# Attention pooling and normalising shared out anew between VectorE and ScalarE, with two banks for the transposes

### Which function is being tuned?

```python
attn_in = tanh(einsum('bsd,da->bsa', x, W1) + b1)
scores  = einsum('bsa,a->bs', attn_in, v)
p       = softmax(where(mask, scores[:, None, :], -1e30))
pooled  = einsum('bjl,bld->bjd', p, x) / cnt[..., None]
ms      = mean(pooled * pooled, axis=-1, keepdims=True)
h       = pooled * rsqrt(ms + eps)              # each expert: silu((h * rw) @ W1) @ W2
gates   = softmax(pooled @ router_w)            # top 2 of 14, renormalised
x       = x + routed_experts + shared_experts
```

### Which lines change?

ScalarE squares two of the four batches of a quarter and VectorE the other two. The separate normalising multiply is gone: ScalarE forms the high part as pooled times scale, and VectorE the residual as pooled times scale minus high part, both batch by batch. The transposes alternate between two PSUM banks, the even quarters are copied by ScalarE and the odd ones by VectorE, and the router multiplications follow two quarters behind. ScalarE's weight roundings from number 2 on stand behind this stretch; those from 8 on stand behind the first routing's exponentials.

```diff
@@ TensorE
             def hidden_T(q):
                 pe.wait_ge(s_hlo, q + 1)
-                if q >= 1:
-                    pe.wait_ge(s_hT, q)
+                if q >= 2:
+                    pe.wait_ge(s_hT[q % 2], q // 2)
...
-                        mm = pe.transpose(bank16(4)[:, (k * QB + j) * P:(k * QB + j + 1) * P],
+                        mm = pe.transpose(bank16(4 - q % 2)[:, (k * QB + j) * P:(k * QB + j + 1) * P],
...
             for q in range(NQ):
                 hidden_T(q)
-                if q >= 1:
-                    logits(q - 1)
+                if q >= 2:
+                    logits(q - 2)
+            logits(NQ - 2)
             logits(NQ - 1)
@@ ScalarE
-                for j in range(QB):
+                for j in range(2, QB):
                     b = QB * q + j
                     ins = nc.scalar.activation(squares_out[:, j * D:j * D + D], pooled[:, b, :], ACT.Square,
                                                accum_out=ssq[:, b:b + 1])
...
             def hidden_hi(q):
-                act.wait_ge(s_h0, q + 1)
-                nc.scalar.copy(hl[:, QB * q:QB * q + QB, 0:D], pooled[:, QB * q:QB * q + QB, :]).then_inc(s_hhi, 1)
+                act.wait_ge(s_h0, 1)
+                for b in range(QB * q, QB * q + QB):
+                    ins = nc.scalar.mul(hl[:, b, 0:D], pooled[:, b, :], rr[:, b:b + 1])
+                ins.then_inc(s_hhi, 1)
+
+            def copy_hT(q):
+                act.wait_ge(s_hTp, q + 1)
+                nc.scalar.copy(hT[:, :, q * QB * P:(q + 1) * QB * P],
+                               bank16(4 - q % 2).rearrange("p (k t) -> p k t", k=2)).then_inc(s_hT[q % 2], 1)
...
             for q in range(NQ):
                 hidden_hi(q)
-                split0(q + 2)
-            route_act(0, 0)
-            for i in range(NQ + 2, E0):
+                if q >= 2 and q % 2 == 0:
+                    copy_hT(q - 2)
+            copy_hT(NQ - 2)
+            for i in range(2, E0):
+                if i == 8:
+                    route_act(0, 0)
                 split0(i)
@@ VectorE
+            def squares(q):
+                dve.wait_ge(s_pooled, q + 1)
+                for j in range(2):
+                    b = QB * q + j
+                    ins = v.scalar_tensor_tensor(squares_out[:, j * D:j * D + D], pooled[:, b, :], 1.0, pooled[:, b, :],
+                                                 ALU.mult, ALU.mult, accum_out=ssq[:, b:b + 1])
+                link(ins)
...
-            def normalise(q):
-                bs = slice(QB * q, QB * q + QB)
-                v.tensor_tensor(pooled[:, bs, :], pooled[:, bs, :],
-                                rr[:, bs].unsqueeze(2).broadcast_to([P, QB, D]), ALU.mult).then_inc(s_h0, 1)
...
             def hidden_lo(q):
                 dve.wait_ge(s_hhi, q + 1)
-                v.tensor_tensor(hl[:, bs, D:2 * D], pooled[:, bs, :], hl[:, bs, 0:D],
-                                ALU.subtract).then_inc(s_hlo, 1)
+                for b in range(QB * q, QB * q + QB):
+                    ins = v.scalar_tensor_tensor(hl[:, b, D:2 * D], pooled[:, b, :], rr[:, b:b + 1], hl[:, b, 0:D],
+                                                 ALU.mult, ALU.subtract)
+                ins.then_inc(s_hlo, 1)
...
             pool_divide(1)
+            squares(0)
             masks(5)
             pool_divide(2)
+            squares(1)
...
             for q in range(5, NQ):
                 pool_divide(q)
+                squares(q - 1)
+            squares(NQ - 1)
             split0(0)
             split0(1)
             rms_scale()
-            normalise(0)
-            normalise(1)
             for q in range(NQ):
                 hidden_lo(q)
-                if q + 2 < NQ:
-                    normalise(q + 2)
-                if q >= 1:
+                if q >= 2 and q % 2 == 0:
                     copy_hT(q - 1)
             copy_hT(NQ - 1)
             route(0, 0)
```

More of the change, by code:

```diff
@@ L270, in build @@
         s_pool = sem("s_pool"); s_pooled = sem("s_pooled"); s_ssq = sem("s_ssq"); s_sqrt = sem("s_sqrt")
-        s_h0 = sem("s_h0"); s_hhi = sem("s_hhi"); s_hlo = sem("s_hlo"); s_hTp = sem("s_hTp"); s_hT = sem("s_hT")
+        s_h0 = sem("s_h0"); s_hhi = sem("s_hhi"); s_hlo = sem("s_hlo"); s_hTp = sem("s_hTp"); s_hT = [sem("s_hT_even"), sem("s_hT_odd")]
         s_lg = [sem("s_lg0"), sem("s_lg1")]; s_diff = [sem("s_diff0"), sem("s_diff1")]
@@ L554, in logits @@
             def logits(q):
-                pe.wait_ge(s_hT, q + 1)
+                pe.wait_ge(s_hT[q % 2], q // 2 + 1)
                 for j in range(QB):
@@ L1127, in copy_hT @@
                 v.tensor_copy(hT[:, :, q * QB * P:(q + 1) * QB * P],
-                              bank16(4).rearrange("p (k t) -> p k t", k=2)).then_inc(s_hT, 1)
+                              bank16(4 - q % 2).rearrange("p (k t) -> p k t", k=2)).then_inc(s_hT[q % 2], 1)
             def route(l, g):
@@ L1220, in rms_scale @@
                 dve.wait_ge(s_sqrt, 1)
-                link(v.reciprocal(rr[:, :], sq[:, :]))
-            def normalise(q):
-                bs = slice(QB * q, QB * q + QB)
-                v.tensor_tensor(pooled[:, bs, :], pooled[:, bs, :],
-                                rr[:, bs].unsqueeze(2).broadcast_to([P, QB, D]), ALU.mult).then_inc(s_h0, 1)
+                v.reciprocal(rr[:, :], sq[:, :]).then_inc(s_h0, 1)
+                dve.wait_ge(s_h0, 1)
             def hidden_lo(q):
-                bs = slice(QB * q, QB * q + QB)
                 dve.wait_ge(s_hhi, q + 1)
-                v.tensor_tensor(hl[:, bs, D:2 * D], pooled[:, bs, :], hl[:, bs, 0:D],
-                                ALU.subtract).then_inc(s_hlo, 1)
+                for b in range(QB * q, QB * q + QB):
+                    ins = v.scalar_tensor_tensor(hl[:, b, D:2 * D], pooled[:, b, :], rr[:, b:b + 1], hl[:, b, 0:D],
+                                                 ALU.mult, ALU.subtract)
+                ins.then_inc(s_hlo, 1)
             masks(4)
@@ L1237, in _ @@
             pool_divide(1)
+            squares(0)
             masks(5)
             pool_divide(2)
+            squares(1)
             masks(6)
             pool_divide(3)
+            squares(2)
             masks(7)
             pool_divide(4)
+            squares(3)
             late_constants()
```

### What did one profiled run look like?

The page is one execution under the profiler, slowest core; times in us unless marked ns, Lnnn a source line. Parts: engine busy times, 40 slices in busy tenths (PEclk is TensorE's granted clock), DMA queues, the critical chain, the costliest instruction groups (busy, mean ns, idle before and its releaser), DMA issues.

```text
span 502.4 us, 12090 instructions
## 1 busy us (share of the span) xinstructions
PE 356.0 (71%) x3919; PEld 295.1 (59%) x3919; DVE 370.1 (74%) x948; ACT 256.8 (51%) x614; POOL 275.9 (55%) x277
## 2 busy tenths in 40 slices
PE   4965345595779999999769639807999999980000
PEld 1344342463658889888647427606999999980000
DVE  5574877898867888888788588553888888888322
ACT  2367836683756666656445225314676777650000
POOL 7000003888887720277777757777770027776772
PEclk9997557598799999999955555556999999996555
DMA  8996014344356999999521145115999889945231
GB/s 199 298 385 264 0 55 121 122 137 126 120 205 226 344 340 352 313 345 344 187 69 54 52 152 213 54 53 162 317 345 330 303 299 322 357 128 148 75 92 47
DMA packets 79005, 101.22 MB, mean 201 GB/s; under 512 B 10144, under 2 KB 59376, under 8 KB 78960
## 3 DMA queue, kind: packets, MB, share of 16 engines
q1 hardware_dynamic: 41568, 56.52, 32.4%
q10 hardware_dynamic: 28880, 27.29, 16.8%
q0 software_dynamic: 8512, 16.85, 11.3%
HBM read 34.01 MB, written 31.72 MB: 131 GB/s over the span
## 4 chain that ended last, share of the span: by engine, by line
PE 49%; DVE 23%; ACT 9%; issue 9%; POOL 5%; DMA 2%; ACTq 1%; POOLq 0%; DVEq 0%; SPq 0%
PE ps L650 5%; POOL records L425 5%; PE ps L652 5%; PE ps L651 5%; PE ps L745 4%; PE ps L629 3%; PE ps L666 3%; PE ps L668 3%; PE ps L667 3%; DVE hidden_hi L1322 2%; ACT hidden L904 2%; PE ps L481 2%; DVE hidden_lo L1327 2%; DVE y_rows L1336 2%; PE ps L724 2%
## 5 line engine op out<-in xcount | busy, mean ns | idle before, releaser
L413 POOL DMA_INDIRECT rows<-rows_hl,slot_index x128 | 141.5, 1105 | 114.6 <-DVE slot_index L1180 76.5
L425 POOL DMA_INDIRECT records<-expert_out,slot_index x94 | 90.9, 967 | 63.5 <-DMA expert_out<-y_rows 35.4
L897 ACT COPY xt<-ps 128x512 f16<-128x512 f16 x104 | 60.9, 588 | 56.4 <-PE ps L629 39.3
L425 POOL DMA_INDIRECT xT<-expert_out,slot_index x32 | 32.0, 1000 | 39.0 <-DMA expert_out<-y_rows 29.6
L629 PE MATMUL ps<-ident,row_ring 128*128 128x128 f16 x416 | 40.5, 222 | 12.8 <-issue 12.1
L650 PE MATMUL ps<-xt,record_ring 128*128 128x256 f16 x156 | 43.5, 279 | 2.2 <-ACT xt L897 1.6
L651 PE MATMUL ps<-xt,record_ring 128*128 128x256 f16 x156 | 43.3, 277 | 0.0
L652 PE MATMUL ps<-xt,record_ring 128*128 128x256 f16 x156 | 43.3, 277 | 0.0
L1327 DVE TENSOR_TENSOR hidden_lo<-hidden,hidden_hi 128x512 f16<-128x512 f32 x58 | 40.4, 696 | 2.0
L629 PEld LDWEIGHTS ps<-ident,row_ring 128*128 128x128 f16 x416 | 32.1, 99 | 15.5 <-issue 12.1
L666 PE MATMUL ps<-record_ring,hidden_hi 128*128 128x128 f16 x216 | 40.2, 219 | 1.1 <-DVE y_rows L1336 1.1
(11 more groups left out here) (257 smaller groups left out, 1175.9 us busy)
## 6 DMA issues: line engine op xcount, KB each, us to landing
row_ring<-rows ACTq DMA_DIRECT2D x52, 256.0 KB, 3.5
expert_out<-y_rows ACTq DMA_DIRECT2D x52, 256.0 KB
record_ring<-records SPq DMA_DIRECT2D x24, 418.0 KB, 4.3
hT<-records SPq DMA_DIRECT2D x22, 418.0 KB, 4.4
record_ring<-records SPq DMA_DIRECT2D x30, 256.0 KB
hT<-records SPq DMA_DIRECT2D x28, 256.0 KB, 4.0
rows<-cond_w SPq DMA_DIRECT2D x1, 3840.0 KB, 13.3
rows<-cond_w SPq DMA_DIRECT2D x1, 3584.0 KB, 21.3
```

The source lines that it names most:

```text
L413: nc.gpsimd.indirect_dma_start(rows_d[g], bass.IndirectOffsetOnAxis(ap=idx[:, l, k, b:b + 1], axis=0), hl[:, b, :], None).then_inc(s_scat[ ...
L425: nc.gpsimd.indirect_dma_start(gathered(l, b)[:, k, :], None, y_d[g], bass.IndirectOffsetOnAxis(ap=idx[:, l, k, b:b + 1], axis=0)).then_in ...
L897: nc.scalar.copy(xt[:, b, :, :].rearrange("p k s -> p (k s)"), bank16(b)[:, 0:2 * SLOTS]).then_inc(s["xt"], 1)
```

### What were the times without the change?

| what | before |
| --- | --- |
| time, median of 3 runs | 504.8 us (503.7 to 505.96) |
| the profiled execution's own time | 504.53 us |
| its span in the trace | 502.4 us |
| busy share of the span: TensorE, VectorE, ScalarE, GpSimd | 71%, 74%, 51%, 55% |
| 28 to 53 us, late pooling: busy TensorE, VectorE, ScalarE | 12.83, 15.29, 19.01 us; granted clock 0.81 |
| 53 to 71.05 us, scales to last copy: busy TensorE, VectorE, ScalarE | 10.23, 15.51, 11.64 us; granted clock 0.50 |
| 71.05 to 82 us, first routing: busy TensorE, VectorE, ScalarE | 6.14, 8.36, 5.26 us; granted clock 0.55 |
| 82 to 150 us, shared experts: busy TensorE, VectorE, ScalarE | 46.19, 58.41, 43.62 us; granted clock 0.85 |

### What happened to the run time?

Faster: a run takes 1.0% less time than it did.

The changed kernel takes 498.9 us (median of 4 runs, 498.56 to 502.35) against 504.8 us: a ratio of 0.9897, 95% interval 0.9855 to 0.9938. Measured again (the fifth experiment) it is 0.9915, 0.9883 to 0.9947. The ratios are formed over all runs, so they can differ slightly from the quotient of two medians.

What follows compares the result with a forecast made beforehand. One core-wide chain, pooling to routing, limited by VectorE before the change, sets the order. Stretch savings of 3.5 to 4 us plus about 1.5 us of pooling start routing about 5.5 us earlier: 504.8 - 5.5 = 499.3 us, range 496.5 to 503.0.

Steps and rivals of the forecast that it cites:

- a head start of about 5.5 us: First routing on VectorE: starts about 5.5 us earlier, and the shift reaches the end, 504.8 to 499.3 us.
- The stretch from row scales to last copy: Normalising, splitting, transposing and copying eight quarters: 14 us instead of about 18, saving 3.5 to 4 us.
- the 0.9 us for a quarter's four scalings on ScalarE: In the stretch: four 128-wide operations per quarter, on ScalarE and VectorE each, replace one 512-wide one, estimated at 0.9 us.
- What limits the stretch: In the stretch: TensorE's transposes, 1.03 us a quarter, plus logits about 12 us; ScalarE or VectorE about 11 us each.
- all fourteen: ScalarE in the stretch: the change takes its fourteen weight roundings out of there.
- ScalarE's wait: ScalarE, both chains moving with the routing: the moved weight roundings fit into its wait; no separate size given.
- The pooling: Before the row scales: ScalarE's squares, 1.17 us a quarter, are halved; about 1.5 us of that should survive.
- Both chains behind the routing: After the routing: first scatter (slot indices) and weight split for VectorE's residuals move with it, about 5.5 us.
- Small operations that eat the gain: ScalarE in the stretch: 32 at 0.6 us plus four copies, 23 us instead of 18; near 508 us; slower 0.06.

Runs made afterwards that it cites:

- the fifth experiment: The changed kernel measured again with no edit, against the kernel before on the same chip: 499.47 us (6 runs), ratio 0.9915, 0.9883 to 0.9947.

### Why the forecast of 499.3 us held, and which of its terms did not

**Main cause.** The first routing starts 4.9 to 5.4 us earlier (66.13 and 65.65 us in two traces, 71.05 before), and the shared experts, which wait behind it on VectorE, pass that on to the end: 498.9 and 499.5 us against 504.8 and 503.8. With about 5 us of useless VectorE work put between the last copy and the routing the kernel took 505.9 us, so the head start is what the time hangs on. The forecast of 499.3 us for a head start of about 5.5 us lies between the two measurements. Its path, the routing's earlier start passed on to the end, is what the runs show; that the total came out so close is in part luck. Two of its terms were wrong in opposite directions: the stretch gave 1.2 to 1.7 us less than forecast, the pooling 1.3 us more.

**The stretch from row scales to last copy: forecast 14 us, saving 3.5 to 4. Mis-sized.** From the reciprocal of the row scales to the routing it took 15.69 us in each of four traces with the fused scaling, against 18.01, a saving of 2.3 us. The term that failed is the 0.9 us for a quarter's four scalings on ScalarE. They take 1.17 to 1.19 us, because one starts every 0.29 to 0.30 us. VectorE's four took 1.15 us, also above the 0.9 us. The profile of before held a clue for ScalarE, in two of its groups by form (busy us, mean ns of one, idle time before):

```profile
L830 ACT ACTIVATE records<-record_ring,vector_cols 128x256 f16<-128x256 f32 x6 | 3.0, 503 | 0.0
...
L831 ACT ACTIVATE records<-record_ring 128x256 f16<-128x256 f32 x6 | 2.4, 400 | 0.0
```

ScalarE's rounding of 128x256 weights with a scale per row took 503 ns, the one with a constant scale 400 ns, about 100 ns more for an instruction that reads its scale from memory. Thirty-two scalings with such a scale make about 3 us of ScalarE's time, by estimate. The Trainium skill says the same in "ScalarE: Activation LUTs", What ACT_TABLE_LOAD costs: each per-partition pointer operand adds about 93 ns to an ACTIVATE of 186 ns plus 0.833 ns per column, and neighbours overlap by about 93 ns; from this, 293 ns from start to start is an estimate for 128 columns, and the trace agrees with its 0.29 to 0.30 us.

**What limits the stretch: forecast TensorE, with about 12 us of work against 11 on the others. Wrong.** It was ScalarE. In the stretch after, ScalarE was busy for 14.9 us of 15.7 (1.7 us of it with weight roundings behind its last copy), VectorE for 11.9 us and TensorE for 9.3. The forecast's 12 us for TensorE is above even the 10.23 us that it was busy in the stretch before, and its 11 us for VectorE above the 10 us that its own terms add up to. In the profile after, VectorE is idle 2.6 us waiting for ScalarE's high parts, while ScalarE is idle 0.6 us. With eight weight roundings put back between the quarters the stretch grew from 15.69 to 20.40 us and the kernel took 504.3 us, the same as without the change. Moving the roundings out is thus a condition of the gain, and not the whole of it: with the squares back on ScalarE and the roundings where the change puts them, the time was 502.7 us. What it would give in the kernel before was not tried; there eight of the fourteen roundings stood in the stretch, not all fourteen as the forecast had it, and the other six behind the routing's exponentials. That the moved ones fit into ScalarE's wait held: its wait for the routing's exponentials shrank from 9.27 to 1.80 us, and they still started 5.67 us after the routing.

**The pooling: forecast 1.5 us. It gave more.** With VectorE taking half of the squares and nothing else changed, the row scales came 2.8 us earlier, and the kernel took 502.6 us against 504.3. The last quarter's pooling on TensorE began 1.92 us earlier, and it took 1.16 us instead of 2.09, which the forecast did not have in its sum. In the kernel before TensorE sat idle for 2.43 us ahead of it, and the granted clock over it was 0.50 (1.2 GHz); with half of the squares moved TensorE sat idle for 1.2 us, and the granted clock over it was 1.00 (2.4 GHz). The second trace of the changed kernel shows 1.35 us, at 0.81. That the shorter wait brought the higher clock was not shown.

**Both chains behind the routing move with it: held, but only one of them matters.** The first scatter moved by 4.94 us and the weight split by 4.95. Holding the scatters back by 7.2 us, however, cost 1.3 us, and even that may be clock. So the chain that counts is the shared experts', by elimination: no run held that chain back by itself.

**Small operations that eat the gain, the forecast's way to a slower time.** A 128-wide scaling was feared at 0.6 us, that of the whole quarter; half of that was measured from start to start.

**What stays open.** By their ratios the moved squares alone give 0.24%, the rest of the change alone 0.27%, and both together 0.85% or 1.03%. Their head starts, 2.8 and 3.0 us, add up to more than the whole's 4.9 to 5.4, while the times add up to less than the whole's, and the head starts do not explain that. Nor is it known why the 5 us of useless work ended 0.2% above the kernel before. From the routing to the first copied tile the eight traces (two of the changed kernel, one of each other kernel) range from 78.6 to 81.6 us. In three of them TensorE's granted clock fell in the shared experts' last multiplication, and from its start to the first copied tile it took 5.70 us instead of 4.07, so the fall there goes with 1.6 us in a single execution; whether it explains the sums is not shown. The two banks, the shared copies and the fused scaling were not measured apart from one another.

### What carries over to other kernels?

Where two engines hand a tile back and forth, add up what each has per step after the change, with the duration of the very form it will run, operands included; the engine with the largest sum sets the pace, and work that does not belong to the step has to leave that engine first. A gain ahead of a serial section is worth its full size if a chain behind it has no slack; hold back one of the chains to learn which one that is.

### What did the runs show of the hardware that was not expected?

- The last eight pooling multiplications took 2.09 us after an idle time of 2.43 us, in both traces with all squares on ScalarE, at a granted clock of 0.50. After an idle time of 1.2 to 1.9 us, with half of the squares moved, they took 1.16 us in four traces, at about 1.00, and 1.35 and 1.64 us in two, at 0.81 and 0.66.
- The idle time just before does not settle it. Ahead of the shared experts' last multiplication TensorE sat idle for 2.49 to 2.50 us in all eight traces; the granted clock stayed at 1.00 in five and fell to 0.50 in three, and the changed kernel's two traces fall one into each group. From the start of that multiplication to the first copied tile it took 4.07 to 4.08 us in the five and 5.70 to 5.71 in the three.
- On VectorE a square of 128 columns with its sum took 0.28 us and its accumulator's read 0.08 us, about 0.21 us from start to start; on ScalarE the same took 0.30 and 0.19 us, and the next one began 0.29 us after.
